# Loading a streamed matrix in 1 MB transfers with 8 KB rows in place of 512 KB with 4 KB, through the same 4 MB ring

### Which function is being tuned?

```python
def reference(x, adj, ...):
    x = _layernorm(x + _L0_gnn_ref(t, x, adj))
    x = _layernorm(x + _L1_gnn_ref(x, adj, adj, ...))
    return x

def _L0_gnn_ref(t, x, A):
    Ax = A @ x
    outer = 0.01 * jnp.sum(x * Ax, axis=1, keepdims=True)
    return 1.0 - 0.1 * x - outer

def _L1_gnn_ref(h, node_adj, edge_adj, W_gat, a_gat, ...):
    d = jnp.diag(node_adj)
    A = node_adj - jnp.diag(d)
    support = jnp.concatenate([(A > 0) @ h, (A < 0) @ h], axis=1)
    edge_output = gru_cell(support, h, ...)
    node_output = gru_cell(gat(h, A, A, W_gat, a_gat), h, ...)
    return d[:, None] * edge_output + d[:, None] * node_output
```

### What does the change do?

A strip call with even n loads the strips n and n + 1 in one transfer into the slots n % 8 and n % 8 + 1, which lie side by side; a call with odd n does nothing. The load waits until strip n - 7 is used. Each double slot has one semaphore, which both strips of the pair are waited on. The input is laid out on the host so that a pair has 8 KB in one piece for each partition. What the engines compute stays.

```diff
-        s["strip"] = [sem(f"strip_loaded{i}") for i in range(RING)]
+        s["strip"] = [sem(f"strip_loaded{i}") for i in range(RING // 2)]
...
         def strip(t, k):
             n = t * HALVES + k
+            if n % 2:
+                return
             if n >= RING:
 
-                sp.wait_ge(s["gram_used"], n - RING + 1)
-            sp.dma_start(ring[:, n % RING, :], a["rows"][n]).then_inc(s["strip"][n % RING], 16)
+                sp.wait_ge(s["gram_used"], n + 2 - RING)
+            sp.dma_start(ring[:, n % RING:n % RING + 2, :].rearrange("p e n -> p (e n)"), a["rows"][n // 2]
+                         ).then_inc(s["strip"][n % RING // 2], 16)
...
-            dve.wait_ge(s["strip"][n % RING], 16 * (n // RING + 1))
+            dve.wait_ge(s["strip"][n % RING // 2], 16 * (n // RING + 1))
...
-    shapes = dict(rows=[OTHERS * HALVES, P, HALF], slab=[N, OWN], xT=[D, N], wT=[D, 2, D], a12=[D, 2], wie=[P, 2, 3, D],
+    shapes = dict(rows=[OTHERS * HALVES // 2, P, 2 * HALF], slab=[N, OWN], xT=[D, N], wT=[D, 2, D], a12=[D, 2], wie=[P, 2, 3, D],
...
-        strips = rows.reshape(OTHERS, P, HALVES, HALF).swapaxes(1, 2).reshape(OTHERS * HALVES, P, HALF)
+        strips = rows.reshape(OTHERS, P, HALVES // 2, 2 * HALF).swapaxes(1, 2).reshape(OTHERS * HALVES // 2, P, 2 * HALF)
```

### What does the profiler show before the change?

The page is one execution under the profiler, slowest core; times in us unless marked ns, Lnnn a source line. Parts: engine busy times, 40 slices in busy tenths (PEclk is TensorE's granted clock), DMA queues, the critical chain, the costliest instruction groups (busy, mean ns, idle before and its releaser), DMA issues. The chain is left out here.

```text
span 915.6 us, 9066 instructions; the slowest of 8 cores (910.2 to 915.6 us)
## 1 busy us (share of the span) xinstructions
PE 749.1 (82%) x2500; PEld 419.7 (46%) x2500; DVE 578.0 (63%) x971; ACT 342.2 (37%) x951; POOL 248.2 (27%) x365
## 2 busy tenths in 40 slices
PE   3699887777777777777878989988999889898994
PEld 2465544444444444444444445454444545454442
DVE  3677666666666666666666666665666866666743
ACT  2535342434242434332433343333333345554321
POOL 1132231313131313131313131313131353434312
PEclk9999999999999999999999999999999999999996
DMA  9999999999999999999999999999999988999700
GB/s 211 283 305 338 321 336 317 333 321 333 322 327 324 328 328 328 329 323 335 318 336 323 331 329 331 326 333 317 338 323 334 276 266 248 286 282 293 230 1 14
DMA packets 76232, 271.84 MB, mean 297 GB/s; under 512 B 9808, under 2 KB 10128, under 8 KB 76176
## 3 DMA queue, kind: packets, MB, share of 16 engines
q1 hardware_dynamic: 76176, 271.21, 93.0%
HBM read 270.92 MB, written 0.26 MB: 296 GB/s over the span
## 5 line engine op out<-in xcount | busy, mean ns | idle before, releaser
L625 DVE SCALAR_TENSOR_TENSOR ring<-ring,ps 128x1024 f32<-128x1024 f32 x448 | 542.0, 1221 | 291.0 <-DMA ring<-in_rows 180.0
L496 PE MATMUL ps<-pair,still 128*128 128x512 f32 x1792 | 535.9, 428 | 145.2 <-DVE ring L625 106.5
L496 PEld LDWEIGHTS ps<-pair,still 128*128 128x128 f32 x1792 | 314.9, 193 | 385.6 <-DVE ring L625 227.1
L295 ACT CAST still<-pair 64x128 fp32r<-64x128 f32 x224 | 66.4, 296 | 347.7 <-PE ps L496 342.2
L447 POOL TENSOR_TENSOR cnt<-cnt,sgn 128x1024 f32<-128x1024 f32 x64 | 152.9, 2390 | 70.5 <-ACT sgn L306 70.1
L423 POOL TENSOR_SCALAR small<-small 128x1 f32<-128x1 f32 x56 | 10.8, 194 | 481.4 <-ACT y L323 481.4
L306 ACT ACTIVATE sgn<-slab 128x1024 fp32r<-128x1024 f32 x64 | 67.0, 1048 | 52.3 <-issue 36.2
L549 PE MATMUL ps<-slab,xh 128*128 128x512 f32 x168 | 78.9, 592 | 0.0
L309 ACT ACTIVATE junk<-sgn 128x1024 bf16<-128x1024 f32 x64 | 67.7, 1058 | 2.0
L525 PE MATMUL ps<-slab,x_all 128*64 128x512 f32 x88 | 42.5, 605 | 5.1 <-DMA slab<-in_slab 5.0
L549 PEld LDWEIGHTS ps<-slab,xh 128*128 128x128 f32 x168 | 31.6, 188 | 23.7 <-issue 20.2
(11 more groups left out here) (124 smaller groups left out, 300.9 us busy)
## 6 DMA issues: line engine op xcount, KB each, us to landing
ring<-in_rows SPq DMA_DIRECT2D x448, 512.0 KB, 13.3
slab<-in_slab SPq DMA_DIRECT2D x64, 512.0 KB, 15.0
slab<-in_xT SPq DMA_DIRECT2D x8, 256.0 KB, 14.6
out<-slab SPq DMA_DIRECT2D x2, 128.0 KB, 2.0
wie<-in_wie SPq DMA_DIRECT2D x1, 192.0 KB, 20.3
whh<-in_whh SPq DMA_DIRECT2D x1, 96.0 KB, 18.7
wihn<-in_wihn SPq DMA_DIRECT2D x1, 48.0 KB, 17.6
wT<-in_wT SPq DMA_DIRECT2D x1, 32.0 KB, 20.7
```

What stands on the lines that cost most here:

```text
L295: nc.scalar.copy(still[dst, t % STILL, part, :], pair[src, cols].bitcast(F32)).then_inc(s["still_made"], 1)
L496: last = mm(gram(g)[:, e, :], still[:, t % STILL, part, :], pair[:, cols], start=part == 0, stop=part == 1)
L625: nc.vector.scalar_tensor_tensor(out=ring[:, n % RING, :], in0=ring[:, n % RING, :], scalar=1.0, in1=gram(at["gram", t, k]).rearrange("p e ...
```

### How fast was the old version?

| | |
|---|---|
| time, median of 3 runs | 915.54 us (913.88 to 918.24) |
| the profiled execution, span of its slowest core | 915.6 us (cores 910.2 to 915.6) |
| read from memory by that core | 270.92 MB, 296 GB/s over the span |
| PE (TensorE) busy | 749.1 us, 82% |
| DVE (VectorE) busy | 578.0 us, 63% |
| ACT (ScalarE) busy | 342.2 us, 37% |
| POOL (GpSimd) busy | 248.2 us, 27% |
| ring loads | 448 of 512 KB, median 13.3 us from issue to landing |
| slab loads | 64 of 512 KB, median 15.0 us |

### What was expected?

The prediction took loads to bound the kernel from about 45 to 715 us, then TensorE. Only a rate 0.5% better counted: 915.5 - 3.4, so 912 us, with a range of 896 to 923 us.

### Did it help?

The edit saved 1.3% of the run time.

The changed kernel takes 904.62 us (903.35 to 905.29, 4 runs); the kernel before took 915.22 us (913.88 to 918.24, 4 runs) beside it. The ratio is 0.9866 with a 95% interval of 0.9833 to 0.9899: 10.6 us less. Beside two later runs of the changed kernel, on two chips, the kernel before took 906.59 and 904.79 us, and the ratios were 0.9861 (0.9816 to 0.9907) and 0.9889 (0.9866 to 0.9912). So the kernel before took 1% less than in this first set of measurements, and the gain stays. Times are medians of all executions of a run; ratios leave out the slow ones, in which one die showed a lower granted clock, so the two can differ by some tenths of a percent.

What follows compares the result with a forecast made beforehand.

Steps and rivals of the forecast that it cites:

- where nothing is to be had: From 720 to 860 us TensorE sets the pace; VectorE's largest wait is 44.6 us for products, so no gain there.
- kept whole at 8 KB: Condition on the ring's row packets: they double to 8 KB only if the hardware does not split them.
- The rate, the step that failed: In the load-bound stretch, larger packets give a rate at most 0.5% better in 670 us: 3.4 us off.
- The prediction's other case: In the load-bound stretch a cost per packet does matter: 3% on the rate, about 896 us; no chance of its own.
- The completions: Ring transfers and their small completion packets are halved, which pays only if a cost per packet sets the 327 GB/s.
- The coarser ring: Slot pairs reload one use later, about 1.9 us; covered by 3 MB queued, and by 11 us in TensorE's stretch.
- the prediction's other side: Shallower queue lets fast engines run dry while loads bind: 2% of 670 us lost, 929 us; slower overall had 0.24.
- absorbed: At the start the first strip waits for 0.5 MB more, at no cost since the total of bytes is the same.

### Why the prediction came out right in direction and small in size

The main cause, outright: the kernel is bound by its loads until about 670 us, and in that stretch the DMA engines need about 11 ns for each row packet on top of its bytes. The change doubles the packets of the ring from 4 KB to 8 KB, which leaves 141 row packets per MB of all loads in place of 244, and the rate rises by 2%, from 328 to 335 GB/s (from 333 to 340 in a later pair of traces on one chip). The proof is the run in which the same 1 MB transfers from the same places in memory were cut back to pieces of 4 KB, by sending the two halves of a row to ring slots that are not neighbours: 909.67 us against 895.57 on the same chip. With the slots left neighbours and the rows cut in memory instead, the kernel was no faster than before either (908.28 us against 904.48).

**What bounds the kernel, and where nothing is to be had.** The prediction said that loads bind until about 715 us, and that TensorE sets the pace after. That held: the last slab load was issued 13.7 us earlier (671.4 us against 685.1), and the rest of the span took 230.1 us after 230.5.

**The packets are kept whole at 8 KB.** The prediction left this open as a condition. They are: 28727 packets of 8 KB.

**The rate, the step that failed.** The prediction allowed 0.5% on the rate, 3.4 us. Measured were 2.1% on the rate, four times as much, 13.7 us up to the last slab load in the first pair of traces, and 10.6 us between the medians. It had argued that the same 4 KB packets went at 381 to 410 GB/s for four microseconds, 160 ns each (160 to 172 by these rates) in place of 200, so that "most of the limit seems to lie outside the engines" and larger packets do not widen it. The first half may well hold, as the fast moment shows that some 30 to 40 ns of the 200 can fall away at the same packet size. The second does not follow, and the runs contradict it: with a full queue the engine time per MB was 47.0, 48.1 and 50.3 us at 141, 244 and 451 row packets per MB, so that time for the bytes and time for the packets add up. By an estimate from these numbers 11 ns of 200 are 5.5%; the change saves half of that on the ring's bytes, 85% of the load, which gives 2.3% beside 2.1 measured. Why a limit outside the engines does not swallow the 11 ns was not tested. The prediction's other case, "a cost per packet does matter, 3% on the rate gives about 896 us", was the right mechanism, with about two thirds of its size. The range of 896 to 923 us held the 904.62 measured only because it was wide enough for both cases; the gain of 10.6 us is three times the 3.4 that were forecast.

The Trainium skill bears on this in two places. "Perfetto Trace Analysis", section "DMA Optimizations", advises batching small transfers into larger ones, for example 2 KB into 4 or 8 KB, when a kernel is bound by its DMA. Read as the size of a row packet, the traces agree in direction, with 3.6% less rate at 2 KB and 2.1% more at 8 KB, though its "dramatically" is not borne out at these sizes; read as the size of a whole transfer, they do not, as 1 MB in place of 512 KB with the same packets gained nothing (ratio 1.0036). "DMA: Bandwidth & Descriptors", in its section "Measured (HBM→SBUF, 128 partitions, SWDGE, issued from GpSimd)", takes about 10.5 ns per packet from the floor of a transfer of 4 KB in 64 packets. That is the time of a whole small transfer divided by its packets, while the 10.5 to 12.3 ns measured here are time of one engine for each packet of 2 to 8 KB issued by SyncE; the likeness of the figures is no confirmation, and no run here times such a transfer by itself.

**The completions.** The prediction counted the smaller number of completion packets as a part of what a cost per packet would give back. They are worth nothing that shows: with 1 MB transfers and 4 KB packets, thus half the ring's completions, the kernel took 908.28 us, and with 512 KB transfers issued in pairs, thus all of them, 906.80 us, both beside 904.48 for the kernel before.

**The coarser ring, called covered.** In TensorE's stretch it is: a pair lands in 6.6 us (predicted 8), and VectorE waits for no load there. Over the whole kernel it is not free. With the old 512 KB transfers merely issued in pairs the time rose by 0.31% (0.11 to 0.51), 2.8 us by the ratio, and with 1 MB transfers of 4 KB packets by 0.36 to 0.54%, 3 to 5 us. Most of the 2.8 us is lost in one place. From 40 to 60 us the queue's share is, in the kernel before, with the old transfers issued in pairs, and in the changed kernel:

```profile
q1 hardware_dynamic: 1683, 6.11, 98.8%
```

```profile
q1 hardware_dynamic: 1673, 6.09, 86.7%
```

```profile
q1 hardware_dynamic: 804, 5.30, 83.6%
```

So the queue stands idle for 2.4 and 3.0 us more of these 20 us. It is so in all six traces that issue strips in pairs into 128 partitions: the share, as a mean of eight cores, is 0.85 to 0.93 there and 0.99 to 1.00 in the three that issue strip by strip, and from 60 to 100 us it is 1.00 in all. In this stretch VectorE waits for products (6.2 us before, 5.1 after) and for no load, and a transfer is issued only when it gives slots free; SyncE's waits for them, before and after, are fewer and longer:

```profile
SPq L247 <- DVE ring L625: 17.8, 10, 4.8
```

```profile
SPq L249 <- DVE ring L628: 18.6, 5, 6.5
```

This is the prediction's other side, a shallower queue that runs dry; it had counted on 3 MB still queued at each landing. It came, but once and for some 3 us, and not as the 2% of 670 us that gave 929: from 100 to 650 us the queue stays at 99.6%. In the same start VectorE multiplies its first strip at 14.0 us and not at 12.4 (at 13.2 with the old transfers issued in pairs), which the prediction called absorbed; how much of the idle time comes from that and how much from the pairing was not separated. The rest of the loss with 1 MB transfers of 4 KB packets is open. So the packets alone are worth 14 to 15 us, and about 10 stay.

### What carries over to other kernels?

Where the DMA queue is at 99% or more, as it was here, count packets and not transfers. In this kernel 22784 fewer row packets up to the last slab load, at about 11 ns and over 16 engines, are an estimate of 15.7 us; 13.7 and 10.6 us were measured in two pairs of traces, after some 3 us lost to the coarser ring. A short burst at a higher rate was no sign that the cost per packet is hidden. A buffer that is reloaded in larger steps can leave the queue idle in a stretch in which the engines, and not the loads, set the pace, and in this kernel, which loads bind later on, that time was not won back. When a size is tested, keep the transfer spread over all 128 partitions, and compare within one set on one chip: the kernel before took 915.2 us in the first set and 904.5 to 906.6 on three chips later, a difference as large as the effect.

### What did the runs show of the hardware that was not expected?

With the ring loaded into 64 neighbouring partitions at a time (8 KB each, two transfers for 1 MB) the full queue moved 221 GB/s from 300 to 500 us, against 333 and 334 GB/s on the same chip with transfers into 128 and 4 KB packets, and the kernel was 39% slower. What makes such transfers slow was not tested.

The rate of the same kernel from 100 to 650 us was 328 GB/s in the first set and 333 GB/s in a later one, and its time 915.2 and 905.4 us. The three chips that the later runs name agree within 0.3% (904.5, 906.6 and 904.8 us); which chip the first set had is not known, so whether the chip or something else makes the 1% is open.

A row that is 8 KB in one piece in memory but goes to two places in a partition counts as two packets of 4 KB, and costs as much as two rows (244 row packets and 48.2 us of engine time per MB, against 141 and 47.0 uncut). Two pieces of 4 KB in memory that go to neighbouring slots count as two as well (244 per MB): the shorter piece of the two sides sets the packet.
